# Sorting edges into tiles on VectorE: fewer and smaller operations per block in the first pass of a graph network kernel

**Trace summary.** One profiled execution on the slowest core, in us unless ns is written; L12 is line 12 of the kernel. 1 busy time (PEld: TensorE's weight loads), 2 busy tenths in 40 slices (PEclk: granted clock), 3 DMA queues, 4 the chain that ended last, 5 costly groups with the idle time before them and its releaser, 6 DMA issues.

```text
span 1543.5 us, 35073 instructions
## 1 busy us (share of the span) xinstructions
PE 1312.6 (85%) x13033; PEld 1205.6 (78%) x13033; DVE 1159.4 (75%) x2458; ACT 1199.4 (78%) x1397; POOL 1058.1 (69%) x1015
## 2 busy tenths in 40 slices
PE   0488888888888898789989899679999999999993
PEld 0387778787887888677767787579999999999993
DVE  7899999999999998622545433467887888888885
ACT  6588888888898897767878788567777687777873
POOL 4647757777676862677777777367777777777771
PEclk9899999999999999899999999899999999999997
DMA  6343444444444433675556565678878787887872
GB/s 180 87 142 132 150 146 144 135 145 147 143 143 147 141 96 99 171 221 147 163 154 175 173 178 164 203 204 237 240 234 217 223 254 217 233 250 238 242 217 63
DMA packets 191400, 269.87 MB, mean 175 GB/s; under 512 B 29416, under 2 KB 149896, under 8 KB 191224
## 3 DMA queue, kind: packets, MB, share of 16 engines
q1 hardware_dynamic: 163576, 210.86, 43.3%
q0 software_dynamic: 27648, 56.68, 14.5%
HBM read 190.99 MB, written 76.44 MB: 173 GB/s over the span
## 4 chain that ended last, share of the span: by engine, by line
POOL 24%; DVE 23%; PE 21%; issue 17%; ACT 7%; DMA 4%; DVEq 3%; SPq 0%; ACTq 0%; POOLq 0%
POOL rows_all L1009 23%; PE banks L1395 20%; DVE region_b L1874 3%; DVE dst_hot L1874 2%; ACT near_wide L1327 2%; DMA rows_all<-table,src_all 2%; ACT near L1294 2%; DVE src_hot L1874 2%; DVE src_in_all L1874 1%; DVEq L1951 1%; DVE region_b L1906 1%; DVEq L2394 1%; DVE hot L1874 1%; POOL region_b L1026 1%; DVE from_hot_end L1874 1%
## 5 line engine op out<-in xcount | busy, mean ns | idle before, releaser
L1009 POOL DMA_INDIRECT rows_all<-table,src_all x864 | 1004.3, 1162 | 381.4 <-issue 272.7
L1294 ACT ACTIVATE near<-banks 128x1024 fp32r<-128x1024 f32 (+2 forms) x288 | 236.2, 855 | 78.0 <-PE banks L1395 76.1
L1327 ACT ACTIVATE near_wide<-near_in 128x1024 fp32r<-128x1024 uint8 (+1 forms) x288 | 238.5, 886 | 70.7 <-PE banks L1395 63.2
L1395 PE MATMUL banks<-near,htab 128*128 128x256 f32 x1764 | 279.6, 298 | 0.0
L1395 PE MATMUL banks<-near_wide,htab 128*128 128x512 f32 x882 | 232.2, 414 | 13.6 <-ACT near_wide L1327 13.5
L1359 ACT ACTIVATE dst_wide<-dst_slots 128x1792 fp32r<-128x1792 bf16 (+1 forms) x120 | 190.4, 1587 | 59.1 <-DMA dst_slots<-dst_tab 33.7
L1395 PEld LDWEIGHTS banks<-near,htab 128*128 128x128 f32 x1764 | 231.5, 193 | 3.5
L1299 ACT ACTIVATE near_bytes<-near 128x1792 uint8<-128x1792 f32 (+1 forms) x144 | 229.2, 1591 | 4.6
L1395 PE MATMUL banks<-hot,rows_all 128*128 128x128 f32 x1728 | 216.2, 279 | 14.6 <-DMA rows_all<-table,src_all 14.6
L1395 PEld LDWEIGHTS banks<-hot,rows_all 128*128 128x128 f32 x1728 | 208.5, 196 | 18.9 <-issue 12.1
L1395 PEld LDWEIGHTS banks<-near_wide,htab 128*128 128x128 f32 x882 | 163.8, 195 | 60.1 <-ACT near_wide L1327 24.1
(11 more groups left out here) (236 smaller groups left out, 1967.3 us busy)
## 6 DMA issues: line engine op xcount, KB each, us to landing
near_in<-near_tab SPq DMA_DIRECT2D x108, 192.0 KB, 2.6
near_tab<-near_bytes SPq DMA_DIRECT2D x72, 224.0 KB
rows_all<-table,src_all POOLq DMA_INDIRECT x864
near_tab<-near_bytes SPq DMA_DIRECT2D x72, 192.0 KB
src_in_all<-src_tab SPq DMA_DIRECT2D x60, 224.0 KB
region_b<-type_tab SPq DMA_DIRECT2D x60, 224.0 KB
dst_slots<-dst_tab SPq DMA_DIRECT2D x30, 448.0 KB
src_in_all<-src_tab SPq DMA_DIRECT2D x60, 192.0 KB
```

Of the source, the lines that this page charges most:

```text
L1009: nc.gpsimd.indirect_dma_start(out=to[:, c, :], out_offset=None, in_=tab[layer], in_offset=bass.IndirectOffsetOnAxis(ap=cols[:, c:c + 1], ...
L1294: nc.scalar.activation(near[slot][:, at:at + own, :], near_ps[h][:, 0:own, :], ACT.Copy)\
L1327: nc.scalar.activation(wide_piece(n, h), near_slot(n)[:, :, at:at + size, :].rearrange("p b j f -> p j b f"), ACT.Copy).then_inc(near_wide ...
L1395: return nc.tensor.matmul(to, left, right, start=start, stop=stop)
```

**Old kernel.**

| | us |
|---|---|
| median of three runs | 1546.18 |
| lowest and highest | 1541.65, 1551.52 |
| span of the profiled execution | 1543.5 |
| VectorE busy, whole span | 1159.4 (75%) |
| TensorE busy | 1312.6 (85%) |
| ScalarE busy | 1199.4 (78%) |
| GpSimd busy | 1058.1 (69%) |

**Reference program.**

```python
def _gnn_layer(x, W, b, src, dst):
    msg = x[src] @ W.T + b
    summed = jax.ops.segment_sum(msg, dst, num_segments=N_NODES)
    cnt = jax.ops.segment_sum(jnp.ones((src.shape[0],), msg.dtype), dst, num_segments=N_NODES)
    return summed / jnp.maximum(cnt, 1.0)[:, None]
...
h = jnp.maximum(_layernorm(x, axis=-1), 0.0)
h = jax.nn.relu(_gnn_layer(h, W1, b1, src, dst))
x = x + _gnn_layer(h, W2, b2, src, dst)
h = jnp.maximum(_layernorm(x, axis=-1), 0.0)
m = jax.nn.relu(jnp.concatenate([h[src], emb[edge_type]], -1) @ msg_W.T + msg_b)
agg = segment_sum(m, dst) / jnp.clip(deg, 1.0)[:, None]
x = x + layernorm(h + agg @ upd_W.T + upd_b) * ln_g + ln_b
```

**Patch.** Four things change in the sort. The comparison of a block's 32 columns with each other leaves out the quarter in which an earlier column meets a later one, which the triangle `up_to` had set to zero: `same` now holds 48 rows of 16, the late-late quarter first, then the columns against the early half. The triangle multiplies only the two diagonal quarters (32 rows of 16), and the late-late quarter is added to the rows behind them. The spill columns of both codes are written in one operation, in the second piece of `sort_codes`. The slots of all 32 columns are compared in one operation. The tile that follows keeps its place by a filler.

```diff
-        same = take([P, BC, BC], fp16, 2)
-        up_to = take([P, BC, BC], fp16, 2)
+        HC = BC // 2
+        same = take([P, BC + HC, HC], fp16, 2)
+        up_to = take([P, BC, HC], fp16, 2)
+        take([P, (2 * BC * BC - BC * HC - (BC + HC) * HC) // 2])
...
-                                    base=0, pattern=[[1, BC], [-1, BC]], channel_multiplier=0).then_inc(consts, 1)
+                                    base=0, pattern=[[0, 2], [1, HC], [-1, HC]], channel_multiplier=0).then_inc(consts, 1)
...
                 if piece == 0:
-                    steps.done(of_pairs(same, every(tile_flat[:, cols], BC), tile_no[:, cols, :], ALU.is_equal))
+                    later_half = slice(b * BC + HC, (b + 1) * BC)
+                    steps.done(of_pairs(same[:, HC:, :], every(tile_flat[:, b * BC:b * BC + HC], BC), tile_no[:, cols, :], ALU.is_equal))
+                    steps.done(of_pairs(same[:, 0:HC, :], every(tile_flat[:, later_half], HC), tile_no[:, later_half, :], ALU.is_equal))
                     return
                 steps.wait()
-                steps.done(V.tensor_tensor(same, same, up_to, ALU.mult))
+                steps.done(V.tensor_tensor(same[:, 0:BC, :], same[:, 0:BC, :], up_to, ALU.mult))
...
-                steps.done(V.tensor_tensor(same[:, :, 0:16], same[:, :, 0:16], same[:, :, 16:32], ALU.add))
+                steps.done(V.tensor_tensor(same[:, BC:, :], same[:, BC:, :], same[:, 0:HC, :], ALU.add))
...
-                for to, from_, at, n in ((earlier, earlier, 26, 24), (earlier, same, 0, 16), (earlier, earlier, 14, 12)):
+                for to, from_, at, n in ((earlier, earlier, 26, 24), (earlier, same[:, HC:, :], 0, 16), (earlier, earlier, 14, 12)):
...
-                steps.done(V.tensor_tensor(coded[:, :, at + T:at + BUCKETS], tile_by_col[:, :, bass.ds(own, SPILL)],
-                                           split_codes[1][:, cols, 0:1].broadcast_to([P, BC, SPILL]), ALU.mult))
+                if k == 1:
+                    steps.done(V.tensor_tensor(coded.rearrange("p c (k t) -> p k c t", k=2)[:, :, :, T:BUCKETS],
+                                               tile_by_col[:, :, bass.ds(own, SPILL)].unsqueeze(1).broadcast_to([P, 2, BC, SPILL]),
+                                               by_code(split_codes[1])[:, :, :, 0:1].broadcast_to([P, 2, BC, SPILL]), ALU.mult))
...
-                for at in range(0, BC, C):
-                    last = of_pairs(slot_hot[:, at:at + C, :], every(columns1_h, C), slot_pairs[:, at:at + C, :], ALU.is_equal)
-                last.then_inc(coded_ready, 1)
+                of_pairs(slot_hot, every(columns1_h, BC), slot_pairs, ALU.is_equal).then_inc(coded_ready, 1)
```

**Forecast.** VectorE was taken to set the first pass's pace by a small margin. Five terms gave 0.86 us a block, 15.5 us over 18 blocks; three quarters, 12 us, gave 1534 us, range 1524 to 1545 us.

**Effect.** The kernel needs nearly the same time, 0.47% less.

The median after is 1540.69 us (1533.58 to 1546.22, 20 runs) against 1547.22 us before (1541.65 to 1557.59, 20 runs). The ratio is 0.9953, with a 95% interval of 0.9939 to 0.9966: by the ratio 7.3 us less. The profiled execution has a span of 1537.3 us, before 1543.5 us.

The account below looks back on a forecast made before the run.

Parts of the forecast that it names:

- VectorE bounds the first pass, not by much: First pass, 60 to 560 us: VectorE busiest, 131.3 of 140 us; TensorE at 83 to 87%, ScalarE at 82 to 89%.
- The sizes of the operations: Sort of one block on VectorE: savings read from element counts, about 0.53 ns an element; 0.86 us a block.
- the product with the triangle: Sort of each block: the multiplication by the triangle goes from 1024 to 512 elements, 0.27 us less.
- the sum of the halves: Sort of each block: this addition goes from 512 to 256 elements, 0.13 us less.
- the comparison: Sort of each block: comparing columns goes from 1024 to 768 elements but becomes two operations, 0.06 us less.
- the slots: Sort of each block: 4096 elements in one operation of about 2.3 us instead of four, 0.2 us less.
- the feared way to a slower kernel: VectorE at half rate with rows of 16 elements or four dimensions in the spill operation: loss of about 6 us, 1552 us.
- The spill term: Sort of each block: two operations of 310 ns become one of about 0.4 us, 0.2 us less.
- Three quarters of the saved time reach the end: Whole kernel: of 15.5 us saved on VectorE, 12 us come out, as TensorE and ScalarE lie only slightly behind.
- Later passes gain nothing: Passes after the first: GpSimd's gathers lead there, so the saving on VectorE brings no gain.

Follow-up runs that it names:

- slots and spills alone: The kernel before with the slots compared in one operation and the spill columns written in one, nothing else changed; 1543.30 us, 0.9978 of before.
- the triangle alone: The changed kernel with the four slot comparisons and two spill operations of before put back, keeping smaller pairwise comparison, triangle product and sum; 1540.28 us, 0.9952 of before.

**Why the prediction was right about the direction and too high in size.**

**The main cause.** VectorE set the pace of the first pass by a small margin only, and the change used most of this margin up. It took 12.4 us off VectorE in the first pass, and the pass ended 7.1 us earlier (the operation behind its last sums, which writes `has`, starts at 601.3 us; in two traces of the kernel before at 610.9 and 608.4 us, and every distance here goes by the second). The kernel as a whole became 7.3 us faster (0.9953). Work added to VectorE comes out nearly in full: with the slot comparison done twice, it had 29.2 us more to do than in the kernel before, and the pass ended 28.1 us later (a part of this may be TensorE's granted clock, 0.94 from 60 to 200 us in that run and 0.98 in the changed kernel). Work taken away comes out only up to the margin: with some 27 us more left out (the slots of 24 of 32 columns), the pass ended only 4.1 us earlier than in the changed kernel. ScalarE holds a part of the rest: with its conversion to bytes 57.8 us shorter, the pass ended 6.9 us earlier than in the changed kernel.

**VectorE bounds the first pass, not by much: right.** From 60 to 560 us TensorE's wait for the one-hot tiles of dst_hot went from 31.0 to 18.4 us and its wait for ScalarE's near from 26.6 to 35.9 us. The wait of 26.6 us stood in the trace of before, and the prediction left it out: it named TensorE's waits for VectorE and had ScalarE only waiting for TensorE. It also put TensorE and ScalarE 6 to 10% of a stretch behind VectorE; by its rows it is 6 to 12%.

**The sizes of the operations: right in four terms of five.** The prediction added up what each of a block's operations would save. Forecast were 0.27 us for the product with the triangle, 0.13 for the sum of the halves, 0.06 for the comparison, 0.20 for the slots; from start to start the traces show 0.26, 0.14, 0.06 and 0.20. Operations with rows of 16 elements kept the rate of the longer ones (512 elements in 409 to 410 ns, before 417), so the feared way to a slower kernel, half the rate in such rows, did not occur. The Trainium skill, page "VectorE: DVE Perf Modes", section "Side-by-side: where the cycles go for N=2048 bf16", puts a fixed part of about 150 cycles and 8 of pipe fill on one operation, two 16-bit elements in a cycle, and 0.96 cycles in a nanosecond; by that, an estimate for the 4096 slots is (2048 + 158) / 0.96 = 2298 ns, and the trace agrees with 2281 ns.

**The spill term: wrong.** The prediction took 0.2 us a block for one operation in place of two. It was 0.03 us (2.51 us before, 2.48 us after), and with nothing but the spills merged the kernel stayed at 0.9991 of before (0.9967 to 1.0014) and its first pass ended 0.3 us earlier. The two operations of 96 elements lasted 310 ns each, but the next operation started 0.17 to 0.18 us after each of them; the merged one lasts 455 ns and holds the next back by 0.32 us. The prediction added up durations where starts decide. Over 18 blocks this made the sum 15.5 us instead of 12.4.

**Three quarters of the saved time reach the end: probably too much.** By the end of the first pass it was 7.1 of 12.4 us, 57%; by the times of the whole kernel it was 7.3 us, 59%, with an interval of 5.3 to 9.4 us, whose upper end is three quarters. The prediction took this share without working it out, and as one for every size of saving. The one difference in the share that is clear of the scatter between traces is that of the 27 us more left out: 4.1 us came through, 15%. Below that the shares fall too, but within a scatter of 2.5 us between two traces of one kernel: slots and spills alone (4.1 us of work) ended the pass 3.7 us earlier, the triangle alone (8.3 us) 6.4 us. By the times, the triangle alone gave as much as the whole change, 0.9952 (0.9930 to 0.9974) and 0.9953, though these intervals don't exclude a plain sum. Of the 4.7 us between the forecast 12 and the measured 7.3, the spill term accounts for 2.3 (three quarters of 3.1), and the share for the rest, which is within what the interval leaves open.

**Later passes gain nothing: right as far as can be seen.** The sort does not run there. From the operation that writes `has` to the end the changed kernel took 936.0 us and the kernel before 932.6 and 940.4 us in its two traces, so a gain or loss of some us behind the first pass can't be told from traces; the times of the whole kernel (7.3 us) and the end of the first pass (7.1 us) agree. That GpSimd's gathers lead the later passes, as the prediction had it, is not what the busy shares of before say: from 1000 to 1540 us TensorE was busy for 494.3 of 540 us and GpSimd for 376.9.

**Still open** is what holds the pass once both VectorE and ScalarE are lighter (the first pass then ends 8.8 us ahead of the changed kernel). TensorE is the busiest from 200 to 400 us, 176.8 of 200 us, but no run made it lighter. It still waits 26.7 us for dst_hot and 17.3 us for src_in_all from 60 to 560 us, so the order in which VectorE comes to these tiles may also hold it; no run changed that order. The stores of the one-hot tiles, for which VectorE waited 18.1 us with only its own work lighter, are less likely: with ScalarE lighter too this wait was 4.4 us.

**What to carry to other kernels.**

Where three engines hand work around and their busy times lie within about 10% of each other, the first engine's saved time comes out nearly in full only up to its margin: measure the margin with one run that takes far more away and one that adds, and don't use one share for savings of every size. Cost a merge of small operations by the distance from one start to the next, not by their durations. Before reading a few microseconds out of two traces, take a second trace of the kernel before: here the two differed by 2.5 us at the end of the first pass and by 5.3 us at the end.

**What the runs showed of the hardware that was not expected.**

The half-float products that write the spill columns, in rows of three elements, cost far more per element than one with long rows: 96 elements took 310 ns and 192 took 455, 1.5 ns for each element more, against 0.52 in the long ones (4096 in 2281, 1024 in 681). They also have a repeated operand and an operand at an offset from a register, and no run separates these from the short rows. The Trainium skill, page "VectorE: DVE Perf Modes", section "What auto-detection actually checks", asks for 16-bit tensors with a step of one, forward or back, in all operands for the double rate; one operand of the spills is one element read three times over, so the rate of the long operations is not to be expected by it. The trace agrees in direction, but 1.5 against 0.52 ns is a factor of 2.9, and losing the double rate alone would be a factor of two.

Two traces of one program differ in where TensorE's clock falls. In the first trace of before (columns as in the stretches above) it fell behind 3 us in which TensorE had been busy for 1.39:

```profile
100.00:103.00 3.00, 1.39 (x12) 1.11 (x11) 2.86 (x6) 2.97 (x3) 2.15 (x3) 1.00 0.65 220
103.00:106.00 3.00, 2.46 (x12) 2.25 (x12) 2.96 (x6) 1.36 (x2) 2.32 (x3) 0.61 0.50 173
106.00:109.00 3.00, 3.00 (x24) 2.73 (x22) 2.86 (x6) 2.05 (x2) 2.69 (x2) 0.82 0.12 29
```

The second trace has the full clock there:

```profile
100.00:110.00 10.00, 6.90 (x58) 6.18 (x56) 9.68 (x18) 8.81 (x9) 8.17 (x7) 1.00 0.45 147
```

The part of the stretch in which the clock was granted at its lower level, 1.2 instead of 2.4 GHz, goes with the 2.2 us by which the second trace is ahead from there to the end of the first pass, and which every comparison with the first trace alone had counted as a gain. That the clock cost these 2.2 us is not shown by a run of its own.
